# Group convolution of a four-layer graph network on blocks of four batches, with the last layer one turn later

**Profile.** The page is one execution under the profiler, slowest core; times in us unless marked ns, Lnnn a source line. Parts: engine busy times, 40 slices in busy tenths (PEclk is TensorE's granted clock), DMA queues, the critical chain, the costliest instruction groups (busy, mean ns, idle before and its releaser), DMA issues.

```text
span 1455.5 us, 23541 instructions
## 1 busy us (share of the span) xinstructions
PE 1421.9 (98%) x8734; PEld 1060.2 (73%) x8734; DVE 949.1 (65%) x2837; ACT 832.3 (57%) x1486; POOL 182.4 (13%) x229
## 2 busy tenths in 40 slices
PE   6999999999999999999999999999999999999977
PEld 4676667777777777777677777777777777777777
DVE  4666766567665676656765676656766567665673
ACT  3444457554676447764576645756467654667462
POOL 2021100010111111110111111111011110010222
PEclk9999999999999999999999999999999999999989
DMA  5300100021001201012010120002200011001011
GB/s 166 121 5 1 71 1 2 18 77 59 4 26 61 73 29 36 2 63 95 4 36 1 66 95 6 31 8 83 71 8 30 31 59 57 9 29 56 22 49 29
DMA packets 44750, 61.41 MB, mean 42 GB/s; under 512 B 2112, under 2 KB 43998, under 8 KB 44638
## 3 DMA queue, kind: packets, MB, share of 16 engines
q1 hardware_dynamic: 43845, 59.58, 11.8%
q10 hardware_dynamic: 793, 0.33, 0.1%
HBM read 55.61 MB, written 4.10 MB: 41 GB/s over the span
## 4 chain that ended last, share of the span: by engine, by line
PE 95%; DVE 2%; ACT 1%; issue 1%; DMA 0%; POOL 0%; DVEq 0%; POOLq 0%
PE Y L409 27%; PE L L399 25%; PE M L426 7%; PE Z L388 7%; PE M L380 7%; PE L L467 4%; PE M L418 3%; PE L L565 3%; PE L L459 2%; PE L L516 1%; PE L L441 1%; PE L L507 1%; PE L L475 1%; PE L L549 1%; PE L L561 1%
## 5 line engine op out<-in xcount | busy, mean ns | idle before, releaser
L399 PE MATMUL L<-qT,xT 128*125 128x500 f32 x896 | 433.4, 584 | 0.0
L409 PE MATMUL Y<-zaug,S 125*125 125x129 f32 x3584 | 416.4, 273 | 0.1
L409 PEld LDWEIGHTS Y<-zaug,S 125*125 125x125 f32 x3584 | 407.4, 187 | 6.4 <-issue 6.0
L1402 DVE TENSOR_TENSOR S<-S,adjT 125x500 f32<-125x500 f32 x448 | 304.0, 697 | 127.3 <-ACT S L1038 117.3
L1038 ACT ACTIVATE S<-L 125x500 f32<-125x500 f32 x448 | 253.5, 587 | 48.6 <-PE L L399 48.4
L1409 DVE SCALAR_TENSOR_TENSOR ysum<-zaug,Y 125x258 f32<-125x258 f32 x224 | 94.9, 424 | 208.4 <-PE Y L409 208.4
L399 PEld LDWEIGHTS L<-qT,xT 128*125 128x125 f32 x896 | 150.0, 188 | 102.8 <-issue 86.7
L1045 ACT ACTIVATE tT<-M,b 128x500 f32<-128x500 f32 x112 | 75.8, 677 | 195.4 <-PE M L418 195.4
L891 POOL TENSOR_TENSOR rstd<-var_eps,neg_half 125x4 f32<-125x4 f32 (+2 forms) x72 | 75.7, 1053 | 644.3 <-DVE var_eps L1316 532.4
L388 PEld LDWEIGHTS Z<-w0T,xT 128*125 128x125 f32 x896 | 115.3, 189 | 46.2 <-issue 46.2
L426 PE MATMUL M<-tT,w1T 128*128 128x500 f32 x224 | 119.5, 615 | 0.8 <-ACT tT L1045 0.8
(11 more groups left out here) (240 smaller groups left out, 1479.4 us busy)
## 6 DMA issues: line engine op xcount, KB each, us to landing
adjT<-in_adjT SPq DMA_DIRECT2D x18, 976.6 KB
adjN<-in_adj SPq DMA_DIRECT2D x16, 976.6 KB
adj<-in_adjT SPq DMA_DIRECT2D x14, 976.6 KB
X<-in_x SPq DMA_DIRECT2D x15, 250.0 KB
out_x<-X SPq DMA_DIRECT2D x14, 250.0 KB
w1g<-in_w1g SPq DMA_DIRECT2D x1, 640.0 KB
w2g<-in_w2g SPq DMA_DIRECT2D x1, 640.0 KB
out_x<-X SPq DMA_DIRECT2D x4, 125.0 KB
```

The costliest lines, as they stand in the source:

```text
L399: mm(LOGIT[c], x_of(n)[:, chunk(c)], qT[:], start=True, stop=True)\
L409: ins = mm(y_out(ic), S[:, jc, chunk(ic)], zaug[a][:, jc, :], start=(jc == 0), stop=(jc == C - 1))
L1402: tt(S[:, c, :], S[:, c, :], adjT[m % LANES][m // LANES % 2][0:P, c, :], ALU.mult).then_inc(S_ready, 1)
```

**Timings so far.**

- time, median of 3 runs (lowest, highest): 1456.52 us (1456.01, 1457.23)
- profiled execution, its own time and its span: 1457.32 us, 1455.5 us
- TensorE matmul busy: 1421.9 us, 98% of the span
- TensorE weight load busy: 1060.2 us, 73%
- VectorE, ScalarE, GpSimd busy: 949.1, 832.3, 182.4 us
- mean granted TensorE clock: 0.995
- chain that ended last, by engine: PE 95%, DVE 2%, ACT 1%, issue 1%

**Task.**

```
x: (16, 500, 128), adj: (16, 500, 500), zeros and ones
h = relu(layernorm(x));  x += L0(h)     # 7 layers, each:
    q = h Wq + bq;  S = (sigmoid(q h^T) + eps I) * adj;  S /= rowsum(S)
    h = relu(relu((S h) W0 + b0) W1 + b1) + h          # then h Wf + bf
h = relu(layernorm(x));  x += L1(h)     # graph attention: leaky, mask, softmax, product
h = relu(layernorm(x));  x += L2(h)     # group convolution, on the first 25 nodes only
    for 5 groups of nodes: two graph convolutions 128 -> 256 -> 128 with the
    normalized 25 x 25 adjacency, relu; weighted sum of the groups
h = relu(layernorm(x));  x += L3(h)     # 4th layer: layernorm with gamma and beta,
    x3 = h + relu((adj h) W_rel + b_rel + h W_root)
```

**Change tried.**

- The block of L2 is four batches instead of two: R, the rows of a block, goes from 50 to 100, and there are four blocks instead of eight. They run in turns 2, 4 and 6 (blocks 0 to 2) and in the drain (block 3, of which the rows of two batches are there a turn earlier). The hidden products fill two banks of PSUM instead of one.
- L3 of a pair runs in turn p+3 instead of p+2. The drain now does L3 of batch 9 (most of it), of batches 10 and 11, and of the last four.
- In turns 1 to 3 the products Z of some half-layers are put behind the products Y of the half-layer before, instead of ahead of them (z_follows).
- The first chunks of the last four batches make one tile (HEADS) for layernorms, transposes and the first product of L3; conv_first does what doesn't need it, conv_rest the rest, for all four. The order of all engines in the drain is new.
- The constants for a block of 100 rows lie in one tile that is later reused for the hidden activations; three tiles h1 instead of two.

```diff
 G, GN, HID = len(GROUPS), 25, 256
-R = LANES * GN
-GQ = G * PAIRS
+BLK = 2 * LANES
+BLOCKS = B // BLK
+R = BLK * GN
+GQ = G * BLOCKS
...
+        gmask = gtab[0:R, BLOCKS * R:(BLOCKS + G) * R].rearrange("p (g m) -> p g m", g=G)
+        eye = gtab[0:R, (BLOCKS + G) * R:2 * G * R].rearrange("p (g m) -> p g m", g=1)
+        hid = gtab[:].rearrange("p (i n) -> p i n", n=R)
         node_mask = sb("node_mask", [D, G, GN])
-        adj25 = sb("adj25", [R, PAIRS, R])
         w_rel = sb("w_rel", [D, D])
         w_root = sb("w_root", [D, D])
...
-        LAST_ORDER = [(B - 2, 0), (B - 2, 1), (B - 2, 2), (B - 1, 0), (B - 2, 3), (B - 1, 1),
+        HEADS = B
...
+        def ln_set(s, m):
+
+            return m % LANES + (LANES if m // LANES == LAST and ln_sets(s) > LANES else 0)
...
+        def rows_of(m):
+
+            return range(1, C) if SPLIT <= m < B else range(C)
...
+        def rel_rows(m):
+
+            return ysum[:, :, 0:D] if m == HEADS else hw[m % 2][0:P]
...
-        def parts_of_groups(p):
-
-            return (range(G - 1), range(G - 1, G)) if p < LAST else (range(3), range(3, G))
+        def z_follows(p, k):
+
+            return p == 0 or k < 5 and p < 4 or k == 6 and p < 3 or k % 2 == 0 and p == 1 or k == 13 and p < 3
+
+        def parts_of_groups(j):
+
+            return (range(G - 1), range(G - 1, G)) if j < BLOCKS - 1 else (range(2), range(2, G))
+
+        def part_of_hidden(part):
+
+            return slice(G * part, G * (part + 1))
+
+        def rows_gathered(j):
+
+            return R if j < BLOCKS - 1 else LANES * GN
...
         def norm_tile(m):
 
-            return h1[m % 2] if m // LANES < LAST else (yn, xn[LN_IN])[m % 2]
+            if m // LANES == LAST:
+                return (yn, xn[LN_IN])[m % 2]
+            return h1[2] if m in (B - 5, HEADS) else h1[m % 2]
+
+        def last_conv_key(m):
+
+            return ("conv", m, C - 1 if m < B - 7 else 2 if m < B - 4 else 0)
...
-                def group_aggregate(p, bank):
-                    to = fill(("agg", p), bank)
-                    when_emptied(pe, ("normT", p // 2))
-                    pe.wait_ge(h25_ready, p + 1)
-                    if p < LAST:
-                        ins = mm(to[:, 0:G * R], h25[:], normT[:, p, :], start=True, stop=True)
+                def group_aggregate(j, bank):
+                    to = fill(("agg", j), bank)
+                    when_emptied(pe, ("normT", j))
+                    pe.wait_ge(h25_ready, j + 1)
+                    if j < BLOCKS - 1:
+                        ins = mm(to[:, 0:G * R], h25[:], normT[:, j, :], start=True, stop=True)
                     else:
-                        mm(to[:, 0:G * R], h25[0:GN, :], normT[0:GN, p, :], start=True, stop=False)
-                        pe.wait_ge(h25_ready, p + 2)
-                        pe.wait_ge(second_loaded, 16)
-                        ins = mm(to[:, 0:G * R], g25[0:GN, :], norm_second[:], start=False,
-                                 stop=True)
-                    fills_bank(ins, ("agg", p))
-
-                def group_hidden(p, bank, part=0, groups=range(G)):
-                    to = fill(("hid", p, part), bank)
-                    when_emptied(pe, ("agg", p))
-                    for g in groups:
-                        for f in range(2):
-                            i = 2 * g + f
-                            ins = mm(to[:, i * R:(i + 1) * R], w1g[:, g, f * D:(f + 1) * D],
-                                     aggT[:, g * R:(g + 1) * R], start=True, stop=True)
-                    fills_bank(ins, ("hid", p, part))
-
-                def group_support(p, part, bank):
-                    to = fill(("sup2", p, part), bank)
-                    pe.wait_ge(hid_ready, p + 1 + (part if p == LAST else 0))
-                    for i, g in enumerate(parts_of_groups(p)[part]):
+                        k, w = LANES * GN, LANES * GN
+                        cols = to[:, 0:G * R].rearrange("p (g n) -> p g n", g=G)
+                        mm(cols[:, :, 0:w], h25[0:k, :],
+                           normT[0:k, j, :].rearrange("p (g n) -> p g n", g=G)[:, :, 0:w],
+                           start=True, stop=True)
+                        pe.wait_ge(last_loaded, 16 * LANES)
+                        for a in range(LANES):
+                            pe.wait_ge(h25_ready, j + 2 + a)
+                            ins = mm(cols[:, :, w + a * GN:w + (a + 1) * GN], last_rows(a),
+                                     norm_last[:, a, :].rearrange("p (g n) -> p g n", g=G),
+                                     start=True, stop=True)
+                    fills_bank(ins, ("agg", j))
+
+                def group_hidden(j, part, bank):
+                    to = fill(("hid", j, part), bank)
+                    when_emptied(pe, ("agg", j))
+                    for i in range(G * part, G * (part + 1)):
+                        g, f = divmod(i, 2)
+                        ins = mm(to[:, (i - G * part) * R:(i - G * part + 1) * R],
+                                 w1g[:, g, f * D:(f + 1) * D], aggT[:, g * R:(g + 1) * R],
+                                 start=True, stop=True)
+                    fills_bank(ins, ("hid", j, part))
+
+                def group_support(j, part, bank):
+                    to = fill(("sup2", j, part), bank)
+                    pe.wait_ge(hid_ready, j + 1 + (part if j == BLOCKS - 1 else 0))
+                    for i, g in enumerate(parts_of_groups(j)[part]):
                         for f in range(2):
                             ins = mm(to[0:R, chunk(i, D)], hid[:, 2 * g + f, :], w2g[:, g, f, :],
                                      start=(f == 0), stop=(f == 1))
-                    fills_bank(ins, ("sup2", p, part))
...
+                def group_out(j, bank):
+                    to = fill(("gout", j), bank)
+                    when_emptied(pe, ("sup2", j, 0))
+                    when_emptied(pe, ("sup2", j, 1))
                     for g in range(G):
                         ins = mm(to[:, g * R:(g + 1) * R], sup2[:, g, :],
-                                 normT[:, p, g * R:(g + 1) * R], start=True, stop=True)
...
+                def conv_place(m, ic, banks):
+
+                    w = C // banks
+                    return bank_of(("conv", m, ic - ic % w))[0:P, chunk(ic % w, D)]
+
                 def conv_first(m, banks):
 
-                    when_emptied(pe, ("hw", m, 0))
+                    when_emptied(pe, ("hw", m))
                     adj3_when_loaded(pe, m)
+                    w = C // len(banks)
                     for ic in range(C):
-                        to = fill(("conv", m, ic), banks[ic])
+                        if ic % w == 0:
+                            fill(("conv", m, ic), banks[ic // w])
+                        to = conv_place(m, ic, len(banks))
                         if ic:
-                            mm(to[0:P, 0:D], hidden_tile(m)[:, chunk(ic)], w_root[:], start=True,
+                            mm(to, hidden_tile(m)[:, chunk(ic)], w_root[:], start=(ic % w == 0),
                                stop=False)
                         for jc in range(1, C):
                             k = P + 1 if jc == C - 1 else P
-                            mm(to[0:P, 0:D], adj3_tile(m)[0:k, jc, chunk(ic)],
-                               hw[m % 2][0:k, jc, :], start=(ic == 0 and jc == 1), stop=False)
-
-                def conv_rest(m):
-
-                    when_emptied(pe, ("hw", m, 1))
+                            mm(to, adj3_tile(m)[0:k, jc, chunk(ic)], hw[m % 2][0:k, jc, :],
+                               start=(ic == 0 and jc == 1), stop=False)
+
+                def conv_rest(m, banks):
+
+                    when_emptied(pe, ("hw", HEADS))
+                    w, a = C // banks, m - SPLIT
                     for ic in range(C):
-                        key = ("conv", m, ic)
-                        to = bank_of(key)
+                        to = conv_place(m, ic, banks)
                         if ic == 0:
-                            mm(to[0:P, 0:D], hidden_tile(m)[:, chunk(0)], w_root[:], start=False,
+                            mm(to, hidden_tile(HEADS)[:, chunk(a)], w_root[:], start=False,
                                stop=False)
-                        fills_bank(mm(to[0:P, 0:D], adj3_tile(m)[0:P, 0, chunk(ic)],
-                                      hw[m % 2][0:P, 0, :], start=False, stop=True), key)
+                        ins = mm(to, adj3_tile(m)[0:P, 0, chunk(ic)], rel_rows(HEADS)[:, a, :],
+                                 start=False, stop=(ic % w == w - 1))
+                        if ic % w == w - 1:
+                            fills_bank(ins, ("conv", m, ic - ic % w))
...
                 def half(p, k):
                     n = STEPS * p + k
-                    now, q, r = LANES * (p - 1), LANES * (p - 2), LANES * (p - 3) + 1
+                    now, q, r = LANES * (p - 1), LANES * (p - 3), LANES * (p - 4) + 1
```

(244 more changed lines are left out.)

672 lines of the change are left out of this document (322 added, 350 removed).

**Forecast.** The prediction took TensorE to bound the kernel in the turns but not in the drain, where it waits for chains of softmax and layernorm. Sum: 1456.5 - 25 - 8 + 3 = 1426.5 us; predicted 1427 us, range 1416 to 1440.

**Outcome.** The edit saved 1.8% of the run time.

The changed kernel takes 1429.09 us, the median of four runs from 1428.40 to 1431.46; the kernel before took 1456.26 us beside it. The ratio is 0.9818, with a 95% interval of 0.9805 to 0.983: 27.2 us less. The profiled execution took 1431.46 us, its span is 1429.7 us.

A forecast was written before the change was run, and what follows sets the result against it.

The forecast's parts named there:

- one term: Group convolution in the turns: half of all its records go, together 25 us less.
- two others: Later last layer, 8 us less after 5 us longer drain; turns with less filling, 3 us more.
- the 5 us forecast for them: Terms besides the blocks: later last layer 8 us less, turns with less filling 3 us more.
- That 100 columns cost what 50 cost, and four blocks less are 25 us: Group convolution in the turns: hidden 9.3 us, support 10.4 us, output 5.2 us less; 100 columns priced like 50.
- the 200 that it counted: Group convolution records saved in the turns: 80 hidden, 80 support and 40 output.
- That the last layer of two batches takes 13 us out of the turns, of which 5 come back in the drain: 8 us less: Full turns to drain: 112 records at 116 ns, 13 us, move; 8 us vanish in idle time, 5 us lengthen the drain.
- That turns with less filling leave TensorE waiting: 3 us more: Turns with less filling between the layers' products: TensorE may wait for sigmoid and mask, 3 us allowed.
- That a wait of 0.4 us in each half-layer makes it slower, 1465 us: 98 half-layers after the first turn: each waits 0.4 us for masked scores, 39 us, giving 1465 us; slower 0.04.

**Why the prediction was right: one term carried it, and the errors of two others cancelled.**

The prediction gave 1427 us with a range of 1416 to 1440, the kernel took 1429.09. **The main cause is the halved number of products in the group convolution.** Blocks of four batches cost TensorE what blocks of two did, and there are four fewer of them in turns in which TensorE is hardly ever idle (0.2 us of a turn of 175). With blocks of two put back and all the rest of the change kept, the kernel took 1452.09 us: 23.0 of the 27.2 us. The other 4.2 us lie close to the 5 us forecast for them, but that is luck: both terms behind it were wrong, in opposite directions.

Step by step:

1. *That 100 columns cost what 50 cost, and four blocks less are 25 us.* Right in mechanism and nearly in size: 23.0 us. A turn with a block of four batches took 174.7 us, one with a block of two 175.0 us, one without a block 168.9. Making the products of three blocks twice, and nothing else, cost 17.5 us, 5.8 a block (5.2 in the trace of a full turn), so it is the products and not the other engines' work that came with them. The forecast priced a record at its busy time of 116 to 131 ns, where 50 records more made a full turn only 5.2 us longer, 104 ns each; on the other side, 26 records went beyond the 200 that it counted. Up to the drain the run with blocks of two took 25.3 us more, as forecast; its drain was 2.0 us shorter than the changed kernel's (102.2 and 104.2 us at a full clock), where the forecast took the larger block there to cost nothing. The Trainium skill, "TensorE: Matmul & The Clock Gate", section "LDWEIGHTS (loading the stationary operand)", has a weight load take the number of its weight columns divided by 1.2, in ns. For the 128 weight columns of the hidden and output products that is an estimate of 107 ns a record, with 50 or 100 columns streamed, if the load sets the pace; the trace comes near, with 97 to 112 ns for a hidden record and 111 for an output record when they were made twice. For the support products, which have 100 weight columns, the same estimate is 83 ns, and the trace has 110: there the load alone doesn't set the pace.

2. *That the last layer of two batches takes 13 us out of the turns, of which 5 come back in the drain: 8 us less.* This step failed in its sizes: hardly anything is left of the 8 us. A turn without the last layer was 9.2 us shorter than one with it (165.5 and 174.7 us, with Z ahead of Y in both), not 13. With Z behind Y in the turn without, it was 11.2 us shorter (163.5), so some 2 us of the difference are waits that these products had filled. And the drain, whose growth was forecast as 5 us, grew from 97.0 to 104.2 us, the first at a granted clock that fell in it and the second at a full one; between the two profiled executions, in both of which it fell, it grew by 10.0 us. Most of the work that moved in is not what lengthens it: leaving out 32 of the moved products, 7.0 us, shortened the drain by 1.8 us, and the time by 2.0 and 2.9 us in two pairs of executions at equal mean clocks. What grew is what the new drain puts behind the last block. Between the block's way back (its result transposed back to rows) and the last product lie 25.3 us, where 19.6 did: 26 more records, 3.4 us of busy time, and 3.0 us of waiting instead of 0.7. Half of that waiting, 1.5 us, is for the one tile of first chunks, whose cost the forecast took to be covered by other products. And the stores of four batches, which the forecast did not have, end together: 9.5 us of tail instead of 5.75, at the same 108 GB/s. With three quarters of two of these stores left out the tail was 6.5 us.

3. *That turns with less filling leave TensorE waiting: 3 us more.* This term missed two effects of about the same size. The forecast took TensorE's 99% in the first turn from the page's slices, which show no more than nine tenths or above; the trace has 145.15 us of 147.37. The waits in thin turns are there, but the change fills them: with Z put ahead of Y again, and the transposes that go with it, the kernel took 1434.9 us, so this order alone is worth 5.8 us. The prediction listed no such gain. The trace of before called TensorE 99% busy in turn 1, and most of these waits stand as busy time there: the turn with Z ahead was 3.15 us longer with 1.26 us more idle time. On the other side, turn 7 lost its block and is only 0.8 us shorter for it. Its half-layers 9, 10 and 11 take 1.4, 1.9 and 1.4 us more than those of turn 5, because ScalarE and VectorE now do the layernorms of two more batches there; with ScalarE's part moved behind the sigmoids, two waits of 0.9 us for the exponentials were gone. A wait of 1.9 us for VectorE stayed; that its statistics cause it is read from the timeline and was not taken away by a run.

Put together: of the 27.2 us, -23.0 (blocks) and -5.8 (order of Z) were undone by a run each, and +1.6 is left for all the rest, the later last layer, turn 7 and the rebuilt drain, if the two don't overlap. The rest was not undone by itself. The traces of the kernel before and of the run with blocks of two, which differ by that rest and the order of Z, show where it lies: turn 1 is 2.2 us shorter, turns 2 and 3 together 11.2, turn 7 is 2.8 us longer and the drain 5.2 (97.0 and 102.2). Less the 2.4 us that the order of Z is worth in turns 2 and 3 by the trace of its run, the last layer gives back 8.8 us, and turn 7 and the drain take 8.0. So the later last layer with its rebuilt drain is worth about nothing by itself, 1.6 us lost by the one reckoning and 0.8 gained by the other; by the program it is what lets a block wait for its second pair of batches. The run with blocks of two agrees: it is 3.8 us faster than the kernel before, less than the 5.8 us of Z's order alone.

4. *That a wait of 0.4 us in each half-layer makes it slower, 1465 us.* It didn't come: from turn 4 to 6 half-layers without a block take to 0.1 us what they took, except where they lost work.

**What to carry to other kernels.**

Where TensorE is full and its products have few columns, count products, not columns: 100 columns cost what 50 did here, and each record put into a full turn cost about 104 ns. It has an end: from 250 to 500 columns the busy time of a record grew from 343 to 500 ns. A profile that calls an engine 99% busy can still hide waits of some tenths of a microsecond in a step; compare the starts of the same instructions in a stretch with more other work and one with less, and put independent products where the starts are late. Work moved into the idle time of a drain costs little (some 2 to 3 us of 7.0 here), but what is put behind the drain's last block, waits and stores included, shows in full: here the part behind the block grew by 5.7 us and the tail behind the last product by 3.8.

**What the runs showed of the hardware.**

The granted clock of TensorE fell after an idle time of about 1.9 us in some executions and not in others of nearly the same program, and at different places. The changed kernel and its runs with Z ahead, later norms or short stores have three such waits each, of 1.84 to 1.95 us: one in turn 7 and two in the drain. In the changed kernel the clock fell in the drain (windows around the fall, columns as above):

```profile
1333.00:1336.00 3.00, 1.33 (x4) 0.29 (x2) 3.00 (x6) 2.57 (x4) 2.83 (x4) 1.00 0.00 0
1336.00:1340.00 4.00, 3.20 (x18) 2.90 (x18) 1.30 (x4) 1.91 (x5) 0.00 (x0) 0.66 0.00 0
1340.00:1344.00 4.00, 3.64 (x17) 3.64 (x18) 1.73 (x10) 1.29 (x3) 1.01 (x1) 0.50 0.28 92
```

That is 1.2 instead of 2.4 GHz for some microseconds, and it made the drain 2.8 us longer (24.5 instead of 21.7 us to the end of the last Y). With Z ahead of Y it fell in turn 7 instead, after the wait of 1.9 us for xT, and half-layer 11 took 15.7 us instead of 14.0. With the later norms it fell there too, and with the short stores behind none of the three. In the kernel before it fell three times in the drain, with waits of 0.6 to 1.9 us at the fall or just ahead of it. An execution of the changed kernel can so be 2 to 3 us from another for this alone, as large as several of the terms above; its four runs lie between 1428.40 us, at a mean clock of 0.998, and 1431.46, at 0.995.
